# Slot norms: inverse norms spread by two split products instead of one fp32 product; context loaded during the MLP; the first inverse norms from the layer norm's statistics

## The edit

Three parts. In the iterations the inverse norm is itself split (`st_hi` and a rest), both parts go onto diagonals, and two fp32r products with ones, added up in the same bank, spread it. In front of the first iteration no squares are summed: at the end of the MLP stage VectorE works the inverse norms of all slots out of the layer norm's variance and inverse deviation, and all four chunks are spread, with the fp32 product, within `prepare_context`; chunk 3 leaves the first iteration. The loads of `wk`, `wq`, `wv`, the transposed context and `x_cols` are issued at the start of the program into buffers of their own, laid out by partition on the host.

```diff
@@ -178,6 +179,10 @@
             sp.dma_start(w1_32[:], io["mlp_w1"]).then_inc(ld_mlp, 16)
             sp.dma_start(w2_32, io["mlp_w2"]).then_inc(ld_mlp, 16)
             sp.dma_start(rows[:], io["mlp_b2"].partition_broadcast(P)).then_inc(ld_b, 16)
+            early = shared["early"]
+            for name in ("wk", "wq", "wv", "cxT"):
+                sp.dma_start(early[name][:], io["y_" + name]).then_inc(shared["ld_early"], 16)
+            sp.dma_start(early["cols"][:], io["x_cols"]).then_inc(shared["ld_early"], 16)
             sp.wait_ge(consts, 1)
             sp.dma_start(S[64 + KS - 1:64 + KS, 0], io["proj_b"].unsqueeze(0)).then_inc(ld_b, 16)
 
@@ -499,6 +504,11 @@
                 for t in range(c * TPC, (c + 1) * TPC):
                     last = v.tensor_scalar(h2[:, t], hn[:, t], mv[:, t, 0:1], rs[:, t:t + 1], ALU.subtract, ALU.mult)
                 last.then_inc(x1_ok, 1)
+
+            k.step(v.tensor_tensor(ss[:], rs[:], rs[:], ALU.mult))
+            k.step(v.tensor_tensor(ss[:], ss[:], mv[:, :, 1], ALU.mult))
+            k.step(v.tensor_scalar(ss[:], ss[:], EPS_RMS, None, ALU.add))
+            rsqrt_steps(v, k, shared["slot_rs"][:], ss[:], tmp[:, 0:NT])
 
         @block.tensor
         def _(pe):
...
@@ -725,33 +734,52 @@
             def rms(self, v, k, g, c):
 
                 tiles = slice(c * TPC, (c + 1) * TPC)
-                v.wait_ge(stat_mm, g + 1)
+                v.wait_ge(stat_mm, g - NC + 1)
                 k.step(v.tensor_scalar(st[:, 0, tiles], bank[4 + c % 2][:, 0:TPC], 1.0 / D, EPS_RMS, ALU.mult, ALU.add))
                 rsqrt_steps(v, k, st[:, 1, tiles], st[:, 0, tiles], st[:, 2, tiles])
-                if self.reused(c):
+                if self.diag_lo is None:
+                    self.spread(v, st[:, 1], g, c)
+                    return
+                k.step(v.tensor_copy(st_hi[:, tiles], st[:, 1, tiles]))
+                k.step(v.tensor_tensor(st[:, 0, tiles], st[:, 1, tiles], st_hi[:, tiles].bitcast(F32), ALU.subtract))
+                if g >= 2:
                     v.wait_ge(bc_mm, g - 1)
-                factors(v, self.diag, st[:, 1], c % 2, diag_ok, range(c * TPC, (c + 1) * TPC))
+                for j in range(TPC):
+                    t = c * TPC + j
+                    v.tensor_scalar(self.diag[c % 2][:, j * P:(j + 1) * P], ident[:], st_hi[:, t:t + 1].bitcast(F32), None, ALU.mult)
+                    last = v.tensor_scalar(self.diag_lo[c % 2][:, j * P:(j + 1) * P], ident[:], st[:, 0, t:t + 1], None, ALU.mult)
+                last.then_inc(diag_ok, 1)
+
+            def spread(self, v, values, g, c):
+                if g >= 2:
+                    v.wait_ge(bc_mm, g - 1)
+                factors(v, self.diag, values, c % 2, diag_ok, range(c * TPC, (c + 1) * TPC))
 
             def broadcast(self, pe, g, c):
                 pe.wait_ge(diag_ok, g + 1)
-                if self.reused(c):
+                if g >= 2:
                     pe.wait_ge(rsB_ok, g - 1)
-                pe.matmul(bank[6 + c % 2], ones[:], self.diag[c % 2], start=True, stop=True).then_inc(bc_mm, 1)
+                if self.diag_lo is None:
+                    pe.matmul(bank[6 + c % 2], ones[:], self.diag[c % 2], start=True, stop=True).then_inc(bc_mm, 1)
+                else:
+                    pe.matmul(bank[6 + c % 2], ones_r[:], self.diag_lo[c % 2], start=True, stop=False)
+                    pe.matmul(bank[6 + c % 2], ones_r[:], self.diag[c % 2], start=False, stop=True).then_inc(bc_mm, 1)
 
             def keep(self, act, g, c):
                 act.wait_ge(bc_mm, g + 1)
                 act.activation(rsB[:, chunk(c)], bank[6 + c % 2], ACT.Copy).then_inc(rsB_ok, 1)
 
         with ExitStack() as pre:
-            first_sq = sb("y_sq", [P, 2, DH, CH], stack=pre)
             first_diag = sb("y_diag", [P, 2, CH], stack=pre)
-            first = SlotNorm([first_sq[:, i] for i in range(2)], [first_diag[:, i] for i in range(2)], first=True)
+            first = SlotNorm(None, [first_diag[:, i] for i in range(2)])
             dest = dict(kq_hi=kq_hi, kq_lo=kq_lo, v_hi=v_hi, v_lo=v_lo, wi_hi=wi_hi, wi_lo=wi_lo, wh_hi=wh_hi,
                         wh_lo=wh_lo, rs16=rs16, bias=bias, norm=first, st=st, s_ok=s_ok, rsB_ok=rsB_ok, vchain=vchain,
-                        slots_hi=slots_hi, slots_lo=slots_lo)
+                        slots_hi=slots_hi, slots_lo=slots_lo, early=shared["early"], ld_early=shared["ld_early"],
+                        slot_rs=shared["slot_rs"])
             prepare_context(nc, io, pre, bank, dest)
 
 
...
@@ -825,10 +853,11 @@
                     act.activation(u_hi[c % 2], U[c], ACT.Copy).then_inc(u_hi_ok, 1)
 
 
-                act.wait_ge(s_ok, it * GH + 1)
-                norm.squares(act, it * NC + LAST, LAST)
-                slots_hi(act, LAST)
-                norm.keep(act, it * NC + LAST, LAST)
+                if it > 0:
+                    act.wait_ge(s_ok, it * GH)
+                    norm.squares(act, it * NC + LAST, LAST)
+                    slots_hi(act, LAST)
+                    norm.keep(act, it * NC + LAST, LAST)
                 for m in range(MT):
                     n = MROWS[m]
                     act.wait_ge(neg_ok, it * MT + m + 1)
...
@@ -930,10 +960,12 @@
 
                 scale(0, 0)
                 scale(0, 1)
-                slots_lo(v, it * NC + LAST, LAST)
+                if it > 0:
+                    slots_lo(v, it * NC + LAST, LAST)
                 scale(0, 2)
                 scale(1, 0)
-                norm.rms(v, k, it * NC + LAST, LAST)
+                if it > 0:
+                    norm.rms(v, k, it * NC + LAST, LAST)
                 scale(1, 1)
                 scale(1, 2)
                 scale(0, 3)
@@ -1024,7 +1056,8 @@
         @block.gpsimd
         def _(pool):
             for it in range(ITERS):
-                norm.add_squares(pool, it * NC + NC - 1, NC - 1)
+                if it > 0:
+                    norm.add_squares(pool, it * NC + NC - 1, NC - 1)
                 for c in range(NC - 1):
                     norm.add_squares(pool, (it + 1) * NC + c, c)
 
@@ -1057,9 +1090,9 @@
 
                 for i, (m, c) in enumerate(multiplied):
                     score(m, c)
-                    if (m, c) == (1, 1):
+                    if (m, c) == (1, 1) and it > 0:
                         norm.square_sums(pe, it * NC + LAST, LAST)
-                    if (m, c) == (0, 3):
+                    if (m, c) == (0, 3) and it > 0:
                         norm.broadcast(pe, it * NC + LAST, LAST)
                     if c == LAST and m >= 2:
                         update(m - 2)
...
@@ -1170,10 +1201,6 @@
     with nc.Block() as block:
         @block.sync
         def _(sp):
-            for t, name in ((wq, "Wq"), (wk, "Wk"), (wv, "Wv")):
-                sp.dma_start(t[:], io[name].rearrange("(c p) f -> p c f", p=P)).then_inc(ld_w, 16)
-            sp.dma_start(cols[:], io["x_cols"]).then_inc(ld_w, 16)
-            sp.dma_start(cxT[:], io["ctxT"].rearrange("(c p) t -> p c t", p=P)).then_inc(ld_cT, 16)
             sp.wait_ge(zeroed, 1)
             sp.dma_start(cx[:, 0:FULL], io["ctx"][0:FULL * P].rearrange("(t p) d -> p t d", p=P)).then_inc(ld_c, 16)
             sp.dma_start(cx[0:MROWS[-1], FULL], io["ctx"][FULL * P:]).then_inc(ld_c, 16)
@@ -1183,8 +1210,6 @@
 
         @block.gpsimd
         def _(pool):
-            for c in range(FIRST):
-                norm.add_squares(pool, c, c)
             pool.wait_ge(wh_hi_ok, 1)
...
@@ -1194,12 +1219,8 @@
         @block.scalar
         def _(act):
 
-            norm.squares(act, 0, 0)
-            norm.squares(act, 1, 1)
             slots_hi(act, 0)
-            norm.squares(act, 2, 2)
             slots_hi(act, 1)
-            slots_hi(act, 2)
 
             def keys_hi(i):
                 h, c = keys[i]
@@ -1212,6 +1233,7 @@
             norm.keep(act, 0, 0)
             keys_hi(1)
             norm.keep(act, 1, 1)
+            slots_hi(act, 2)
             act.wait_ge(ld_c, 32)
             for m in range(MT):
                 if m >= 2:
@@ -1220,6 +1242,8 @@
             keys_hi(2)
             norm.keep(act, 2, 2)
             keys_hi(3)
+            slots_hi(act, 3)
+            norm.keep(act, 3, 3)
             for i in range(4, len(keys)):
                 keys_hi(i)
             act.wait_ge(ld_g, 48)
@@ -1236,12 +1260,9 @@
         def _(v):
             k = Chain(v, vchain)
             v.memset(cx[:, FULL], 0.0).then_inc(zeroed, 1)
-            v.memset(st[:], 0.0).then_inc(s_ok, 1)
-            v.wait_ge(s_ok, 1)
-
-            norm.rms(v, k, 0, 0)
-            norm.rms(v, k, 1, 1)
-            v.wait_ge(ld_w, 64)
+            norm.spread(v, slot_rs, 0, 0)
+            norm.spread(v, slot_rs, 1, 1)
+            v.wait_ge(ld_early, 80)
             for h in range(DH):
                 v.wait_ge(wkq_mm, h + 1)
                 v.tensor_scalar(wkq[:, h], bank[h][:, 0:D], cols[:, h:h + 1], None, ALU.mult).then_inc(wkq_ok, 1)
```

(91 more changed lines are left out.)

## What the kernel has to compute

```python
x = layernorm(x + decay_attention_and_mlp(x))        # x: 2048 tokens x 256, fp32
x = layernorm(x + slot_attention(x, ctx))            # ctx: 1601 x 256
x = layernorm(x + mixture_of_experts(x))             # 8 experts

def slot_attention(slots, P):
    Pn = rmsnorm(P, input_norm_w)
    k_proj, v_proj = Pn @ Wk.T, Pn @ Wv.T
    for _ in range(3):
        sn = slots * rsqrt(mean(slots**2) + 1e-6) * slot_norm_w
        scores = (sn @ Wq.T) @ k_proj.T / 16
        attn = softmax(scores, axis=-2)                   # over the slots' axis, as the source has it
        attn = attn / (sum(attn, axis=-1) + 1e-6)
        slots = gru_cell(attn @ v_proj, slots)
    return slots
```

## The kernel as it stood

| | |
|---|---|
| time, median of 3 runs | 1352.5 us (1349.87 to 1355.73) |
| profiled execution | 1359.38 us, span 1357.6 us, granted clock 0.93 |
| TensorE busy | 1210.2 us, 89% of the span |
| VectorE busy | 913.8 us, 67% |
| ScalarE busy | 638.1 us, 47% |
| GpSimd busy | 259.9 us, 19% |
| last work of the MLP stage to first score product | 209.4 to 257.7 us |

### Profiler output for the unedited kernel

The page is one execution under the profiler, slowest core; times in us unless marked ns, Lnnn a source line. Parts: engine busy times, 40 slices in busy tenths (PEclk is TensorE's granted clock), DMA queues, the critical chain, the costliest instruction groups (busy, mean ns, idle before and its releaser), DMA issues. The chain is left out here.

```text
span 1357.6 us, 19294 instructions
## 1 busy us (share of the span) xinstructions
PE 1210.2 (89%) x6430; PEld 1005.4 (74%) x6430; DVE 913.8 (67%) x2006; ACT 638.1 (47%) x1084; POOL 259.9 (19%) x324
## 2 busy tenths in 40 slices
PE   7968997699999999999999999999647999999950
PEld 5437894478777777877777787777547999999950
DVE  4645545788855668875557987466765777777747
ACT  4334534354443335443344444343315777777743
POOL 3016001200000000000000000000024666666623
PEclk8868997799999999999999999999657999999985
DMA  5000005000000000000000000060741111111143
GB/s 199 1 0 11 22 17 183 0 1 1 1 0 0 1 0 1 1 1 0 1 1 0 1 1 1 1 247 1 247 157 32 44 43 46 43 43 43 42 145 126
DMA packets 33378, 57.86 MB, mean 43 GB/s; under 512 B 3550, under 2 KB 24480, under 8 KB 32928
## 3 DMA queue, kind: packets, MB, share of 16 engines
q1 hardware_dynamic: 27664, 42.59, 8.9%
q0 software_dynamic: 4416, 12.06, 2.9%
q10 hardware_dynamic: 1232, 2.36, 0.5%
HBM read 44.68 MB, written 12.32 MB: 42 GB/s over the span
## 5 line engine op out<-in xcount | busy, mean ns | idle before, releaser
L714 POOL TENSOR_TENSOR x_E_rest<-x_E_rest 128x512 f32<-128x512 f32 x12 | 15.6, 1298 | 669.5 <-ACT x_E_rest L708 669.5
L75 PE MATMUL x_psum<-x_sn_lo,x_kq_hi 128*128 128x512 f32 (+1 forms) x312 | 126.5, 405 | 10.8 <-PEq L1170 9.3
L75 PE MATMUL x_psum<-x_p_lo,x_v_hi 128*128 128x512 f32 (+1 forms) x312 | 128.3, 411 | 5.2 <-DVE x_p_lo L905 5.2
L76 PE MATMUL x_psum<-x_sn_hi,x_kq_lo 128*128 128x512 f32 (+1 forms) x312 | 123.5, 396 | 0.0
L76 PE MATMUL x_psum<-x_p_hi,x_v_lo 128*128 128x512 f32 (+1 forms) x312 | 123.5, 396 | 0.0
L77 PE MATMUL x_psum<-x_p_hi,x_v_hi 128*128 128x512 f32 (+1 forms) x312 | 123.4, 396 | 0.0
L77 PE MATMUL x_psum<-x_sn_hi,x_kq_hi 128*128 128x512 f32 (+1 forms) x312 | 122.9, 394 | 0.0
L75 PE MATMUL e_bank<-e_w_lo,e_g_hi 128*128 128x256 f32 x368 | 107.5, 292 | 0.1
L75 PE MATMUL e_bank<-e_xT_lo,e_w_hi 128*128 128x256 f32 x368 | 105.4, 286 | 1.5 <-DVE e_xT_lo L1777 1.4
L837 ACT ACTIVATE x_e<-x_e,x_inv 128x1024 f32<-128x1024 f32 (+1 forms) x39 | 45.0, 1153 | 129.7 <-DVE x_inv L922 129.6
L76 PE MATMUL e_bank<-e_xT_hi,e_w_lo 128*128 128x256 f32 x368 | 105.1, 286 | 0.0
(11 more groups left out here) (381 smaller groups left out, 3259.2 us busy)
## 6 DMA issues: line engine op xcount, KB each, us to landing
w<-in_w SPq DMA_DIRECT2D x16, 1024.0 KB, 12.5
w<-scratch_results SPq DMA_DIRECT2D x8, 512.0 KB, 7.8
sT<-in_xT ACTq DMA_DIRECT2D x4, 512.0 KB, 12.2
a_x<-in_x SPq DMA_DIRECT2D x4, 512.0 KB, 7.9
scratch_x<-a_h SPq DMA_DIRECT2D x4, 512.0 KB, 2.6
r_x<-scratch_x SPq DMA_DIRECT2D x4, 512.0 KB, 5.5
scratch_x<-r_x SPq DMA_DIRECT2D x1, 2048.0 KB, 12.1
w<-scratch_x SPq DMA_DIRECT2D x1, 2048.0 KB, 8.1
```

What stands on the lines that cost most here:

```text
L75: pe.matmul(out, w_hi, x_lo, start=start, stop=False)
L76: pe.matmul(out, w_lo, x_hi, start=False, stop=False)
L714: pool.tensor_tensor(sq[:, 0], sq[:, 0], sq[:, 1], ALU.add).then_inc(sum_ok, 1)
```

## Forecast, written ahead of the run

The prediction took context preparation as a chain crossing engines and the iterations as mostly bound by TensorE. Its terms, 4 - 0.3 + 2 + 5.5 - 0.5, made about 11 us, to 1341.5 us, range 1336 to 1348 us.

## On the chip

Faster: a run takes 0.71% less time than it did.

The changed kernel takes 1343.82 us (median of 20 runs, 1341.29 to 1351.85) against 1355.39 us (median of 20 runs, 1349.87 to 1359.83). The ratio, which goes by the means, is 0.9929, 95% interval 0.9912 to 0.9946: 0.7% faster, about 9.6 us by the means, 11.6 us by the medians and 8.6 us by the lowest times. The time lies in the forecast range of 1336 to 1348 us, 2.3 us above the forecast 1341.5 us, and the saving is near the forecast 11 us, but several of its terms are off, in opposite directions.

A forecast was written before the change was run, and what follows sets the result against it.

The forecast's parts named there:

- Preparation: Context preparation, a chain crossing engines: loads done and roots at hand gain 4 us, before 0.3 us charged in the MLP stage.
- The key products: Context preparation: with only the weight product, its eviction and two spreading products left ahead, keys start some 6 us earlier.
- ScalarE's squares of the context: Context preparation: these squares, at 232.33 us before, start about 5.5 us earlier.
- The root chain added to the MLP stage: End of the MLP stage: the added chain mostly hides behind the transposes; 0.3 us charged.
- Chunk 3's added work: Context preparation: ScalarE and VectorE also do chunk 3, about 2 us ahead of the chain starting at 240.68 us.
- the remaining 17 us: Context preparation: the 17 us from the chain that starts at 240.68 us to the first score stay.
- First iteration without chunk 3: First iteration: TensorE loses chunk 3's sums, 0.9 us, and its spreading product, 1.0 us: 2 us gained.
- A spreading product split in two: Iterations: fp32 takes 1.0 us, two split products 0.48 us; 0.5 us saved each of eleven times, 5.5 us in all.
- added VectorE work counted as hidden: Iterations: about 1.2 us more VectorE work per product; TensorE arrives later in GRU stages; 0.5 us charged in total for chunk 3.
- strongest rival: Iterations: VectorE's added work comes out of TensorE's time, eleven times 1.2 us, 13 us; about 1355 us with little from preparation.

## Review

### Why the prediction was right, and which terms were not

The kernel became 0.7% faster (ratio 0.9929, 0.9912 to 0.9946) because context preparation, between the MLP and the first scores, fell from 45.6 to 38.7 us and the first iteration lost a chunk's work. That is the main cause, and it takes the loads and the roots together. With the loads early alone the time did not move (ratio 1.0015) and the key products still started 13.1 us after the last copy of the slots, behind two root chains of VectorE. With all of the change except the early loads they started at 12.0 us, behind the loads, and the ratio was 0.9987. With the loads early and the roots at hand they start at 5.9 us. Splitting the spreading products added little: with all eleven in fp32 again the lowest time rose by 1.9 us, and the stages they stand in by 0.5 us in sum. The first iteration's share was read from the stages and not tried alone.

**Preparation: forecast 4 us (3.7 after the chain added to the MLP stage), measured 6.9 us.** The mechanism was right. The key products were forecast 6 us earlier and are 7.2 us earlier (13.06 to 5.88 us); ScalarE's squares of the context were forecast 5.5 us earlier and are 8.7. The other 1.5 us at the squares are the clock, which the forecast left out: before, the first four key records took 3.49 us, in a stretch with a granted clock of 0.57; with the early loads alone, whose keys start no earlier, the same records took 1.98 us and preparation lost 1.5 us. So 5.4 us of the 6.9 are the earlier start less chunk 3's work. The root chain added to the MLP stage, for which 0.3 us were charged, is hidden but for 0.1 to 0.2 us: it ended 0.08 us after the last copy, and the next record starts 0.60 us after that copy, against 0.37 us before. Chunk 3's added work cost 1.9 us against 2 forecast (8.7 us at the squares, 6.8 us at the chain behind them), and the remaining 17 us stayed (17.0 and 16.9).

**First iteration without chunk 3: forecast 2 us, measured 3.3 us** (160.4 to 157.1 us; 157.7 us in two profiles of variants). Two parts were left out of the forecast: a wait of 0.5 us ahead of the dropped product, and the clock, which stood at its 1.2 GHz level for 4.67 us at the start of this stage before and for 2.98 us now, some 0.8 us by the estimate above. Why the low clock reaches less far is not shown.

**A spreading product split in two: forecast 0.5 us saved each, measured 0.36 to 0.39 us.** The forecast set a record's duration, 1.0 us, against a start-to-start time, 0.24 us for a split product. These are different measures. Start to start, in GRU stages, the kernel before and then the changed one:

```profile
448.75 1.02 PE L739 MATMUL x_psum<-x_E_rest,ones 128*128 128x512 f32 x2
449.20 0.80 PE L75 MATMUL x_psum<-x_sn_lo,x_wh_hi 128*128 128x512 f32 x1
449.84 0.40 PE L76 MATMUL x_psum<-x_sn_hi,x_wh_lo 128*128 128x512 f32 x1
```

```profile
431.21 0.40 PE L765 MATMUL x_psum<-x_diag_parts,x_ones_r 128*128 128x512 f32 x1
431.45 0.40 PE L766 MATMUL x_psum<-x_diag_parts,x_ones_r 128*128 128x512 f32 x1
431.68 0.39 PE L76 MATMUL x_psum<-x_sn_lo,x_wh_hi 128*128 128x512 f32 x1
431.91 0.40 PE L77 MATMUL x_psum<-x_sn_hi,x_wh_lo 128*128 128x512 f32 x1
```

From the spreading product's start to the start of the second product behind it, 1.09 us became 0.70 us: 0.39 us. The three GRU stages, with three of these products each, are 3.2 us shorter than before, 0.36 us for each product; with all of them in fp32 again they took 3.5 us more, 0.38 us for each. So an fp32 product occupies the array for about 0.47 + 0.39 = 0.86 us, an estimate from these rows, not 1.0. The Trainium skill comes to the same: "FP8 and Floating Point Precision", section "TensorE Precision Notes", has true fp32 as four passes through the array, and "TensorE: Matmul & The Clock Gate", Part 1, gives 215.7 ns from start to start for 512 columns at 2.4 GHz, which makes an estimate of 0.86 us. This case's trace agrees for the whole fp32 product; split products run at about 0.23 us here.

**The step that failed: added VectorE work counted as hidden.** The forecast let all eleven products save time and charged 0.5 us in total for chunk 3. Its strongest rival, that VectorE's added 1.2 us is taken out of TensorE's time each time, is true for two of the eleven. In the GRU stages TensorE reaches the product after the diagonals and nine products gain 3.2 us. In the scores of iterations 2 and 3 TensorE reaches it first: its wait rose from 0.6 to 1.8 us, more than the 0.39 us that the product saves, and these two stretches became 0.7 and 2.3 us longer. The other 1.6 us of the 2.3 are a drop of the granted clock to 0.5 behind the wait of iteration 3. With chunk 3 alone in fp32 they took 158.9 us each, as before the change, and the iterations 690.3 us instead of 693.3; in another profile of the same kernel they took 159.0 and 159.4 us and the iterations 691.3 us. The iterations gained 3.5 us in all where 7 were forecast.

The forecast took too little from preparation and too much from the iterations, and the two cancel: 11 us forecast, 10.4 us by stages, 9.6 us by timed runs. That the sum came out so close is luck. The direction is not, but the forecast had most of the saving in the iterations (7 of 11 us), and most of it came from preparation (6.9 of 10.4 us by stages).

### What to carry to other kernels

Price a matmul by the distance from start to start in a stretch without waits, on both sides of a comparison, never by the duration of its record on one side. When a change moves work from TensorE to VectorE, judge each place by who arrives first: the same helper gained 0.38 us nine times and lost 0.7 us or more twice, and one branch for those two places was worth 2.5 to 3.0 us by stages. Where a product waits for both a load and a chain of computation, removing one alone gains next to nothing; only both together moved it here, by 7.2 us. And look at what the last pass of a loop prepares for the next: in both kernels the third GRU stage still squares, sums and spreads the inverse norms of chunks 0 to 2, although `rsB` is read only where scores are scaled and no iteration follows. Three of the nine products that gained here feed nothing. Leaving them out was not tried.

### What the runs showed of the hardware

Two things had not been expected. First, the granted clock fell to 0.5, the 1.2 GHz level, for 3.4 us in the scores of iteration 3, shortly after the second 1.8 us wait, in each of three profiles with chunk 3 split (from 717.4 us and from 717.6 us in the two of the changed kernel), and in none of five without; it cost 1.6 us in the changed kernel. After the like wait in iteration 2 it did not fall. TensorE had been busy for 13.46 of the 15.6 us ahead of the drop, and for 14.07 of 15 us where it did not come. The Trainium skill, "TensorE: Matmul & The Clock Gate", Part 1, has these same two levels and ties them to the engine's recent activity; the trace agrees in the level. Why one wait brings the drop and its twin does not stays open.

Second, the end of the MLP stage came anywhere from 204.7 to 214.5 us in eight profiles, at 204.7, 204.8 and 214.5 us in kernels whose code up to there is the same. It goes with the clock: the granted clock over the first 200 us was 0.92 in the five profiles in which the stage ended by 205.2 us, 0.90 in the one with 212.1 us, and 0.87 in the two with 214.5 us. What makes one execution differ from the next is not shown. The difference of two single spans, 18 us here, would have doubled the gain of this change. The lengths of its later stages repeated within 0.1 us between two profiles of the changed kernel, but within 0.5 us only between the two of the kernel with chunk 3 in fp32 (157.7 and 157.1 us, 159.4 and 158.9 us in iterations 1 and 3).
